# Query normalisation moved to GpSimd, layer-norm factors folded into the feed-forward weights, a quadrant mask and a new instruction order in a two-layer transformer kernel

**Profiler page.** The page is one execution under the profiler, slowest core; times in us unless marked ns, Lnnn a source line. Parts: engine busy times, 40 slices in busy tenths (PEclk is TensorE's granted clock), DMA queues, the critical chain, the costliest instruction groups (busy, mean ns, idle before and its releaser), DMA issues.

```text
span 459.6 us, 12897 instructions
## 1 busy us (share of the span) xinstructions
PE 390.6 (85%) x4296; PEld 317.6 (69%) x4296; DVE 393.7 (86%) x916; ACT 319.3 (69%) x883; POOL 255.0 (55%) x201
## 2 busy tenths in 40 slices
PE   3978669887989898989898989897989898978854
PEld 1756436665868686868686868686868685867634
DVE  5798589996899998989898989898999999887653
ACT  2445356675878787878787878786878788767711
POOL 2421089796556565656565656564757575663110
PEclk9986878997999999999999999998999998989986
DMA  5521020041111111111111113111111111102000
GB/s 184 173 69 36 2 68 1 26 108 36 47 41 46 40 46 41 46 40 46 40 46 40 46 41 112 41 47 43 57 40 57 40 57 40 47 30 59 19 6 23
DMA packets 25417, 23.27 MB, mean 51 GB/s; under 512 B 9477, under 2 KB 18351, under 8 KB 25391
## 3 DMA queue, kind: packets, MB, share of 16 engines
q1 hardware_dynamic: 25391, 22.93, 16.7%
HBM read 4.92 MB, written 1.05 MB: 13 GB/s over the span
## 4 chain that ended last, share of the span: by engine, by line
PE 44%; DVE 11%; issue 9%; ACT 9%; DMA 2%; POOL 2%; DVEq 0%; SPq 0%; POOLq 0%; ACTq 0%
PE banks L648 8%; PE banks L797 8%; ACT probs L941 6%; PE banks L746 4%; PE banks L729 4%; PE banks L770 4%; PE banks L705 3%; PE banks L694 3%; PE banks L810 3%; PE banks L708 2%; DVE rot_s L1190 2%; DMA x_parts<-x_parts 2%; PE banks L761 1%; DVE ss L1199 1%; PE banks L668 1%
## 5 line engine op out<-in xcount | busy, mean ns | idle before, releaser
L497 POOL TENSOR_TENSOR rnorm<-ssf,minus_half 128x16 f32<-128x16 f32 x32 | 93.0, 2907 | 87.2 <-DVE ssf L1206 87.2
L941 ACT ACTIVATE probs<-banks,nbias,sc 128x128 f32<-128x128 f32 x256 | 113.7, 462 | 4.6 <-DVE nbias L1222 4.3
L489 POOL TENSOR_TENSOR qrot<-rot_c,rot_s 128x512 f32<-128x512 f32 x32 | 40.8, 1275 | 55.7 <-DVE rot_s L1190 55.7
L941 ACT ACTIVATION_READ_ACCUMULATOR probs<-banks,nbias,sc 128x1 f32 x256 | 53.7, 210 | 0.0
L972 ACT ACTIVATE wqkv_sb<-banks,b_sb 114x256 f32<-114x256 f32 (+1 forms) x48 | 22.6, 473 | 40.5 <-PE banks L797 39.6
L729 PE MATMUL banks<-ident,probs 128*128 128x128 f32 x256 | 41.1, 284 | 9.1 <-DVE qT L1227 7.3
L648 PE MATMUL banks<-wqkv_hi,hT_hi 128*128 128x512 f32 (+1 forms) x96 | 42.6, 444 | 6.6 <-ACT squares L933 4.7
L933 ACT ACTIVATE squares<-banks 128x512 f32<-128x512 f32 x64 | 38.1, 598 | 13.5 <-DVE rot_s L1190 13.3
L982 ACT ACTIVATE probsT<-banks 128x512 f32<-128x512 f32 x48 | 28.7, 597 | 26.1 <-PE banks L729 26.0
L1187 DVE TENSOR_TENSOR rot_c<-banks,rot_tab 128x512 f32<-128x512 f32 x64 | 43.6, 682 | 1.3 <-PE banks L648 0.3
L1190 DVE TENSOR_TENSOR rot_s<-banks,rot_tab 128x512 f32<-128x512 f32 x64 | 43.4, 678 | 0.0
(11 more groups left out here) (119 smaller groups left out, 1100.4 us busy)
## 6 DMA issues: line engine op xcount, KB each, us to landing
V<-V_next SPq DMA_DIRECT2D x32, 256.0 KB, 2.3
Vmix<-V_next SPq DMA_DIRECT2D x16, 128.0 KB, 2.4
Vmix<-V SPq DMA_DIRECT2D x16, 128.0 KB, 2.3
wqkv_sb<-in_L_ffn_wqkv_dram SPq DMA_DIRECT2D x2, 768.0 KB, 9.2
xs<-X SPq DMA_DIRECT2D x12, 128.0 KB, 2.0
out_dram<-wqkv_sb SPq DMA_DIRECT2D x8, 128.0 KB, 1.8
x_parts<-x_parts SPq DMA_DIRECT2D x16, 56.0 KB, 2.1
X<-in_L_ffn_w_dram SPq DMA_DIRECT2D x2, 341.0 KB, 4.4
```

What stands on the lines that cost most here:

```text
L489: nc.gpsimd.tensor_tensor((qrot, krot)[which][t][:, :], rot_c[t][:, which, :], rot_s[t][:, which, :], ALU.add).then_inc((s_qrot, s_krot)[w ...
L497: nc.gpsimd.tensor_tensor(rnorm[t][:, :], ssf[:, :], minus_half[:, :], ALU.pow).then_inc(s_rnorm[t], 1)
L941: last = nc.scalar.activation(probs[t][:, h, :], bank_s[:, half, P * (h % 4):P * (h % 4) + P], ACT.Exp, bias=nbias[t][:, h:h + 1], scale=s ...
```

**Timings so far.**

| | before |
|---|---|
| time, median of 3 runs (us) | 461.3 (460.45 to 461.46) |
| profiled execution: time, span (us) | 461.54, 459.6 |
| TensorE busy (us, share) | 390.6, 85% |
| VectorE busy | 393.7, 86% |
| ScalarE busy | 319.3, 69% |
| GpSimd busy | 255.0, 55% |
| TensorE's share of the chain that ended last | 44% |
| GpSimd power `rnorm` (L497), 32 times, mean (ns) | 2907 |
| mean granted TensorE clock | 0.943 |

**Task.**

```python
def _layer(x, wqkv, qs, ksc, wo, lg, lb, w1, b1, w2, b2):
    h = shift_token(x)                      # second half of the width: one token later
    q, k, v = jnp.split(h @ wqkv, 3, axis=-1)          # 8 heads of 64
    q, k = l2norm(to_heads(q)) * qs, l2norm(to_heads(k)) * ksc
    q, k = rotary_xpos(q, k)
    o = local_attention(q, k, v)            # windows of 64, own and previous, masked softmax, scale 8
    x = x + o @ wo
    h = shift_token(x)
    h = (h - h.mean(-1)) / jnp.sqrt(h.var(-1) + 1e-05) * lg + lb
    a, g = jnp.split(h @ w1 + b1, 2, axis=-1)
    return x + (a * jax.nn.gelu(g)) @ w2 + b2
```

**Change tried.** Queries are multiplied by their inverse norm on GpSimd, as the keys were, both in place; the exponential's scale becomes the constant 8, and the small vectors `sc8` go. `w1` is multiplied once by the layer norm's factor on ScalarE, and twelve one-column matmuls at the start make `b1 + w1^T ln_b`; so the affine copy of h2T goes, its rounding moves to ScalarE, and the rest of h2T is taken straight from PSUM. The mask is added to the scores by one one-column matmul and four matmuls of 64 x 64 weights, in place of two of 128 x 128. The order of the instructions in the bodies of TensorE, ScalarE, VectorE and GpSimd changes.

```diff
 # GpSimd
+            def inverse_norms(n, t):
+                pool.wait_ge(s_ssf[t], n + 1)
+                ...
+                nc.gpsimd.tensor_tensor(rnorm[t][:, :], ssf[:, :], minus_half[:, :], ALU.pow).then_inc(s_rnorm[t], 1)
+
+            def normalize(n, t, which):
+                rotated, done = ((s_qrot, s_qnorm), (s_krot, s_knorm))[which]
+                x = heads((qrot, krot)[which][t][:, :])
+                pool.wait_ge(s_rnorm[t], n + 1)
+                pool.wait_ge(rotated[t], n + 1)
+                nc.gpsimd.tensor_tensor(x, x, rnorm[t][:, HEADS * which:HEADS * which + HEADS].unsqueeze(2).broadcast_to(
+                    [P, HEADS, DH]), ALU.mult).then_inc(done[t], 1)
                 if exists(u):
                     add_rotated(u, 0, 0)
                     add_rotated(u, 0, 1)
-                    normalize_k(u, 0)
-                    add_rotated(u, 1, 0)
-                    add_rotated(u, 1, 1)
-                if exists(o):
-                    add_bias(o)
+                    inverse_norms(u, 0)
+                    normalize(u, 0, 0)
+                    normalize(u, 0, 1)
                 if norm:
                     deviation_of_output(b)
                 if exists(o):
                     reciprocal_deviation(o)
+                    add_bias(o)
                 if exists(u):
-                    normalize_k(u, 1)
+                    add_rotated(u, 1, 0)
+                    add_rotated(u, 1, 1)
+                    inverse_norms(u, 1)
+                    normalize(u, 1, 0)
+                    normalize(u, 1, 1)
 # TensorE, once
+            for l in range(DEPTH):
+                for half in range(2):
+                    for c, (at, size) in enumerate(CHUNKS):
+                        ...
+                        last = nc.tensor.matmul(bank_o[0:size, col:col + 1],
+                                                w1_raw[:, l, half * HID + at:half * HID + at + size],
+                                                ln_gb[:, 1, l:l + 1], start=True, stop=True)
 # TensorE, scores
-                for half in range(2):
-                    nc.tensor.matmul(bank_s[:, half, :].rearrange("p (h j) -> p h j", h=4), ident_bf[:, :],
-                                     mask_bf[:, t, :].unsqueeze(1).broadcast_to([P, 4, P]),
-                                     start=True, stop=False, skip_group_check=True)
+                nc.tensor.matmul(bank_s[:, 0, 0:1], ident_bf[:, :], mask_bf[:, t, 0, 0:1],
+                                 start=True, stop=True, skip_group_check=True)
+                for q in range(2):
+                    for half in range(2):
+                        rows = slice(64 * half, 64 * half + 64)
+                        nc.tensor.matmul(bank_s[64 * q:64 * q + 64, half, :].rearrange("p (h j) -> p h j", h=4),
+                                         ident_bf[rows, rows],
+                                         mask_bf[rows, t, q, :].unsqueeze(1).broadcast_to([64, 4, P]),
+                                         start=True, stop=False, skip_group_check=True)
 # TensorE, order of a step
-                if exists(p):
-                    transpose_q(p, 0)
                 if exists(o):
                     transpose_o(o, 0)
                 if exists(p):
+                    transpose_q(p, 0)
                     transpose_k(p, 0)
                 if exists(o):
+                    project_o(o, 0)
                     transpose_p(o, 1, 0)
                 if exists(f):
                     transpose_h2(f)
+                if exists(p):
+                    scores(p, 0)
                 if exists(o):
-                    project_o(o, 0)
-                if exists(p):
-                    scores(p, 0)
+                    transpose_p(o, 1, 1)
                 if exists(f):
                     ffn_up(f, 0)
                     ffn_up(f, 1)
-                if exists(o):
-                    transpose_p(o, 1, 1)
-                if exists(p):
-                    transpose_q(p, 1)
-                if exists(f):
                     ffn_up(f, 2)
+                if exists(u):
+                    project(u, 0, 0)
                 if exists(o):
                     attend(o, 1)
+                if exists(p):
+                    transpose_q(p, 1)
                 if exists(u):
-                    project(u, 0, 0)
                     project(u, 0, 1)
-                    project(u, 0, 2)
 ...
                     project(u, 1, 0)
+                    project(u, 0, 2)
                     project(u, 1, 1)
-                    project(u, 1, 2)
                 if exists(o):
                     project_o(o, 1)
                 if exists(p):
+                    scores(p, 1)
                     transpose_p(p, 0, 0)
-                    scores(p, 1)
                     transpose_p(p, 0, 1)
+                if exists(u):
+                    project(u, 1, 2)
+                if exists(p):
                     attend(p, 0)
 # ScalarE
+            def round_h2T(n):
+                ...
+                nc.scalar.activation(h2T_hi[:, :], bank_k[:, 0:SEQ], ACT.Copy).then_inc(s_h2T_hi, 1)
-                                                ACT.Exp, bias=nbias[t][:, h:h + 1], scale=sc8[t][:, h:h + 1],
+                                                ACT.Exp, bias=nbias[t][:, h:h + 1], scale=QK_SCALE,
 ...
                     exps(p, 0, 0)
+                    copy_qT(p)
                 if exists(u):
                     squares_of(u, 0, 0)
                     squares_of(u, 0, 1)
-                    copy_v(u, 0)
+                if exists(p):
+                    exps(p, 0, 1)
                 if exists(o):
                     copy_oT(o, 1)
-                if exists(p):
-                    exps(p, 0, 1)
+                if exists(u):
+                    squares_of(u, 1, 0)
+                    copy_v(u, 0)
+                    squares_of(u, 1, 1)
+                if exists(p):
                     copy_pT(p, 0, 0)
+                    copy_pT(p, 0, 1)
                 if exists(u):
                     copy_v(u, 1)
-                    squares_of(u, 1, 0)
-                if exists(p):
-                    copy_pT(p, 0, 1)
-                if exists(u):
-                    squares_of(u, 1, 1)
+                if exists(p):
+                    exps(p, 1, 0)
                 if exists(u + 1):
                     round_hT(u + 1)
                 if exists(p):
-                    exps(p, 1, 0)
                     copy_oT(p, 0)
                     exps(p, 1, 1)
 # ScalarE, once
+            for l in range(DEPTH):
+                nc.scalar.activation(w1_raw[:, l, :], w1_raw[:, l, :], ACT.Identity, scale=ln_gb[:, 0, l:l + 1]
+                                     ).then_inc(s_w1_g, 1)
 # VectorE
-            def scale_of_q(n, t):
-                ...
-            def copy_h2T(n):
-                ...
-                nc.vector.tensor_scalar(h2T[:, :], bank_k[:, 0:SEQ], ln_gb[:, 0:1], ln_gb[:, 1:2],
-                                        ALU.mult, ALU.add).then_inc(s_h2T_full, 1)
-            def round_h2T(n):
-                ...
+            def rest_of_h2T(n):
+                ...
+                nc.vector.tensor_tensor(h2T_lo[:, :], bank_k[:, 0:SEQ], h2T_hi[:, :].bitcast(F32), ALU.subtract
+                                        ).then_inc(s_h2T, 1)
-                nc.vector.scalar_tensor_tensor(nbias[t][:, :], smax[t][:, :], -1.0, sc8[t][:, :],
-                                               ALU.mult, ALU.mult).then_inc(s_nbias[t], 1)
+                nc.vector.tensor_scalar(nbias[t][:, :].rearrange("p (odd j) -> p odd j", odd=2),
+                                        smax[t][:, :].rearrange("p (odd j) -> p odd j", odd=2),
+                                        -QK_SCALE, None, ALU.mult).then_inc(s_nbias[t], 1)
 # VectorE, order at the end of a step
                 if exists(u):
-                    scale_of_q(u, 0)
-                if exists(u + 1):
-                    rest_of_hT(u + 1)
-                if exists(u):
+                    sum_squares(u, 1)
                     copy_qT(u)
                 if exists(o):
                     normalize_h2(o)
                 if exists(u):
                     copy_kT(u, 0)
-                if exists(o):
-                    copy_h2T(o)
+                if exists(u + 1):
+                    rest_of_hT(u + 1)
+                if exists(p):
+                    copy_paT(p)
 ...
-                if exists(o):
-                    round_h2T(o)
-                    rest_of_h2T(o)
-                if exists(u):
-                    sum_squares(u, 1)
-                if exists(p):
-                    copy_paT(p)
+                if exists(p):
                     add_attention(p, 0)
```

More of the change, by code:

```diff
@@ L108, in build @@
         w2_sb = sb("w2_sb", [CHUNK, DEPTH, 3, DIM])
-        ln_gb = sb("ln_gb", [P, 2])
+        ln_gb = sb("ln_gb", [P, 2, DEPTH])
+        b1_raw = sb("b1_raw", [CHUNK, DEPTH, 2, 3])
```

(102 more changed lines are left out.)

69 lines of the change are left out of this document (23 added, 46 removed).

**Estimate beforehand.** No engine was taken as full: the engines hand the step to each other. Of 2.1 us a step (about 1.9 plus 0.2 for the mask) 1.5 was counted, 20 us over 13 steady steps, giving 441 us, between 430 and 455.

**After the run.** The edit cost 1.3% of the run time.

The changed kernel takes 466.7 us (median of 4 runs, 465.3 to 469.5) against 461.4 us before (460.5 to 463.4). The ratio is 1.0131, with a 95% interval of 1.0074 to 1.0189: 1.3% slower, where faster was forecast. The profiled execution took 468.01 us with a span of 466.2 us, 6.6 more than the span before, at a mean granted TensorE clock of 0.941 against 0.943.

A forecast was written before the change was run, and what follows sets the result against it.

The forecast's parts named there:

- the stretch between values and mask: Steady step, TensorE from tile 0's values product to the next mask: 5.45 us, 3.5 fillable, so about 1.9 us leave.
- VectorE loses over a microsecond: Steady step, VectorE: loses h2T's affine copy (0.54 us), its rounding and small scalings, so need not stop a 21 us step.
- stays near 16.3 us: Steady step, GpSimd: busy 14.23 us before, gains two normalisations of 1.04 us each and stays near 16.3.
- the mask saves 0.2 us: Step's start, TensorE: the mask's 0.59 us for two matmuls may halve in quadrants, counted as 0.2 us.
- Nothing for start and drain: Outside the 13 steady steps: no gain or loss counted for the kernel's start and drain.
- The rival: Tile 1's q behind power and normalisation: half of 3.9 us holding TensorE in 13 steps costs 26 us, 467 us; slower 0.09.

**Why the prediction was wrong.**

The forecast was 441 us, faster; measured were 466.7 against 461.4. The main cause: VectorE's small instructions with operands in SBUF are held until a GpSimd instruction beside them ends: a sum of the rotated parts of q or k, a normalisation, or a subtraction that splits weights. In the steady step these holds make up about 2.1 us (3.55 us a step for the scalings of the squared norms, of the maxima and of the layer norm and its variance, which take about 1.47 when free), on the loop that now closes the step, so the step stayed at 22.7 us and the twelve steps behind the first result gave 2.5 us, where 20 were forecast over thirteen. At the start, ten such instructions, left over from the first attention's layer norm, took 9.7 us instead of 3.5 while TensorE waited 9.1 us. That and the setup of the folded factors made the kernel slower: with the ten moved beside GpSimd's power, they took 2.65 us and the kernel 461.0 us, a ratio of 1.0018 (0.9992 to 1.0044) to the kernel before.

*That moving the exponentials frees up to 1.9 us of the stretch between values and mask, of which 1.5 is counted.* The mechanism fits. ScalarE now ends 1.6 us ahead of the mask, where before it ended last. With GpSimd's sums and normalisations cut to 64 of 512 columns the step was 21.05 us, close to the 22.78 - 1.5 = 21.3 of the forecast; the same cut in the kernel before left the step at 22.74, so the gain is that of the changed kernel, once VectorE lets it through. How much of it is the order and how much the work taken off VectorE and ScalarE was not separated. ScalarE's part was left out of the sum: its exponentials, 16 a step, fell from 462 to 377 ns, 1.4 us a step.

*That VectorE loses over a microsecond and "need not stop a step of 21 us".* This is the step that failed: it counted the work that leaves and put the holds of what stays at nothing. The work did go: affine copy of h2T 0.55, its rounding 0.29, two scalings of 0.17 each, about 1.2 us. But VectorE's busy time fell by 0.25 only, since the instructions that remain grew. The squared norms' scaling went from 175 to 563 ns, the layer norm's from 344 to 550, and a busy time includes that wait. In the kernel before, the held instructions (0.81 and 0.36 us for the exponential's bias, 0.50 for a variance) lay beside the chain, as ScalarE ended last: with GpSimd's sums and normalisations narrow there, 1.1 us of them left the step and the step fell by less than 0.1. In the changed kernel, with tile 1's sums moved ahead of GpSimd's small powers and no work left out, 1.02 us of the holds left the step and the step fell by 1.05; without q's normalisation 0.87 left and it fell by 0.53; with sums and normalisations narrow 1.99 left and it fell by 1.65. So the step follows the holds, not one for one.

*That GpSimd, with two normalisations more, "stays near 16.3 us" and so does not matter.* Its busy time was 16.31. But GpSimd's cost is not its own length alone: VectorE pays it too, where one of its small SBUF instructions meets a sum, a normalisation or a subtraction.

*That the mask saves 0.2 us.* From its start to the first score the timelines show 0.52 us before (226.12 to 226.64) and 0.34 after (235.18 to 235.52): 0.18.

*"Nothing for start and drain".* This failed too, and set the sign. The first feed-forward result came 7.3 us later, 3.8 of them there when the first projection started. Two parts were taken out, one at a time: the ten held instructions (with them moved the kernel is 5.7 us faster than the changed one by the medians, 5.2 by the ratios), and the twelve one-column matmuls and two scalings that fold the layer norm's factors (without them 463.0 us, a ratio of 1.0042, 1.0010 to 1.0074). Single profiled starts differ: with the same setup the first projection came at 54.26, 55.87 and 58.88 us, TensorE's granted clock from 50 to 60 us being 0.66, 0.65 and 0.50. So the parts are not to be added up.

*The rival: q late behind the power and its normalisation, 467 us.* The number came out by luck (13 times 1.95 us is 25.4, which it rounded to 26); the route did not. TensorE waited for a normalised q once, 2.65 us at the start, and in no steady step. Leaving q's normalisation out gave 461.0 us: it took 0.53 us off the step, in which VectorE's scaling of the maxima then ran free (615 to 172 ns).

Of holds by GpSimd the Trainium skill tells in "SBUF — State Buffer", section "SBUF: two separate sides": VectorE, in a mode that uses both of its ports or with two SBUF inputs, and GpSimd exclude each other from a shared pair of ports, for the whole instruction. The trace agrees for sums, normalisations and subtractions (the scaling of the squared norms took 0.95 us instead of 0.18 and ended 0.04 us behind a sum), though no row shows which mode the scalings ran in; it does not for the power, which held none of ten scalings in 2.9 us.

Open: how much of the 1.8 us lost at the end is due to the same holds was not tried. At the start GpSimd's longer chain has a share that was not separated. From the first projection to the first feed-forward result 71.9 us passed before, 75.4 in the changed kernel and 68.2 with the ten moved, but also only 71.7 without q's normalisation, though the ten were still held there, 8.96 us. TensorE's granted clock was lower too, 0.88 against 0.96 before from 71 to 100 us; with the ten moved it was 0.88 as well. So moving the ten is enough to win the loss back, but they are not shown to be all of it.

**What to carry to other kernels.**

Work given to GpSimd can be paid twice when VectorE has small SBUF-to-SBUF instructions beside it: before moving any, lay the two timelines side by side and look for equal instructions of unequal length, and for ends that coincide. Put VectorE's small SBUF instructions beside GpSimd work that does not hold them (here the power) or beside none, and its PSUM reads beside the rest. When a step's last waiter is taken away, ask which loop closes the step next and what is already inflated on it, and count the start by itself.

**What the runs showed of the hardware.**

VectorE's scalings of 128x8 to 128x128 elements in SBUF that met a GpSimd sum, normalisation or subtraction ended 0.01 to 0.1 us behind it, up to 1.69 us instead of 0.34. Reductions (1.21 us) and copies from PSUM (0.68 us) kept their length beside GpSimd's work. GpSimd's power on 128x16 took 2.91 us and held none of ten scalings beside it, 0.34 us each.

ScalarE's exponential of 128x128 fell from 462 to 377 ns when its scale became a constant in place of a column of factors. The Trainium skill, "ScalarE: Activation LUTs", section "What ACT_TABLE_LOAD costs", gives about 93 ns for each such column operand; the trace agrees, with 85 ns.
